# Packing two heads' random-feature angles into the 128 rows of a second attention, with sine and cosine as separate activations

**Trace summary.** One profiled execution on the slowest core, in us unless ns is written; L12 is line 12 of the kernel. 1 busy time (PEld: TensorE's weight loads), 2 busy tenths in 40 slices (PEclk: granted clock), 3 DMA queues, 4 the chain that ended last, 5 costly groups with the idle time before them and its releaser, 6 DMA issues.

```text
span 372.9 us, 10592 instructions
## 1 busy us (share of the span) xinstructions
PE 326.1 (87%) x4224; PEld 275.3 (74%) x4239; DVE 212.8 (57%) x728; ACT 164.8 (44%) x406; POOL 187.4 (50%) x86
## 2 busy tenths in 40 slices
PE   4999999999986998897998999678787699999884
PEld 3878898788876998887988488455565597887662
DVE  1653224355337565454566640557878668788875
ACT  1146424454323444443454224898882345444440
POOL 0010860200303869899978510392144608879953
PEclk9999999999999999999999779999999689999998
DMA  7999920000000588889561283000001158989623
GB/s 262 426 405 428 425 104 2 31 0 2 28 0 31 179 302 323 346 327 347 205 260 53 82 320 134 0 5 4 2 33 33 56 156 292 302 287 299 250 69 120
DMA packets 15881, 64.59 MB, mean 173 GB/s; under 512 B 2912, under 2 KB 8032, under 8 KB 11104
## 3 DMA queue, kind: packets, MB, share of 16 engines
q1 hardware_dynamic: 14304, 59.83, 43.2%
q0 software_dynamic: 1536, 4.20, 3.5%
HBM read 54.65 MB, written 9.37 MB: 172 GB/s over the span
## 4 chain that ended last, share of the span: by engine, by line
PE 59%; DVE 11%; POOL 8%; DMA 7%; ACT 7%; issue 6%; POOLq 0%; SPq 0%; ACTq 0%; DVEq 0%
PE ps L548 8%; PE ps L911 8%; PE ps L913 6%; PE ps L912 6%; POOL area_q L1126 6%; DMA wslot<-blob_dram 4%; PE ps L555 4%; PE ps L606 4%; PE ps L583 4%; PE ps L1586 4%; DVE area_a L1455 3%; PE ps L1234 3%; PE ps L567 2%; ACT area_a L1432 2%; POOL area_y L703 2%
## 5 line engine op out<-in xcount | busy, mean ns | idle before, releaser
L911 PE MATMUL ps<-xeT,wslot 128*128 128x0 bf16 (+1 forms) x384 | 72.2, 227 | 14.3 <-POOL area_q L1126 4.9
L912 PE MATMUL ps<-xeT,wslot 128*128 128x0 bf16 (+1 forms) x384 | 71.8, 226 | 0.0
L1126 POOL TENSOR_TENSOR area_q<-wslot 128x4096 bf16<-128x4096 f32 x8 | 56.1, 7014 | 23.1 <-DMA wslot<-blob_dram 23.1
L1132 POOL TENSOR_TENSOR area_w<-wslot 128x2048 bf16<-128x2048 f32 x16 | 57.6, 3602 | 3.5 <-DMA wslot<-blob_dram 3.5
L911 PEld LDWEIGHTS ps<-xeT,wslot 128*128 128x128 bf16 x384 | 38.7, 101 | 21.2 <-issue 9.5
L913 PE MATMUL ps<-xeT,area_q 128*128 128x0 bf16 (+1 forms) x256 | 46.2, 224 | 0.0
L911 PE MATMUL ps<-hid,wslot 128*128 128x0 bf16 (+1 forms) x256 | 45.0, 221 | 0.2
L912 PE MATMUL ps<-hid,wslot 128*128 128x0 bf16 (+1 forms) x256 | 44.8, 220 | 0.0
L913 PE MATMUL ps<-hid,area_w 128*128 128x0 bf16 (+1 forms) x256 | 44.8, 220 | 0.0
L1126 POOL TENSOR_TENSOR area_w<-wslot 128x2048 bf16<-128x2048 f32 x8 | 28.8, 3601 | 31.0 <-DVE area_q L1287 20.3
L1000 DVE TENSOR_TENSOR ps<-act_g,ps 128x160 f32<-128x160 f32 x64 | 21.0, 328 | 34.7 <-ACT act_g L958 32.6
(11 more groups left out here) (191 smaller groups left out, 743.3 us busy)
## 6 DMA issues: line engine op xcount, KB each, us to landing
wslot<-blob_dram SPq DMA_DIRECT2D x24, 1024.0 KB, 6.7
wslot<-blob_dram SPq DMA_DIRECT2D x8, 2048.0 KB, 8.1
slots_dram<-hid SPq DMA_DIRECT2D x8, 544.0 KB, 11.1
xe<-slots_dram SPq DMA_DIRECT2D x14, 128.0 KB, 4.9
slots_dram<-ye SPq DMA_DIRECT2D x14, 128.0 KB, 5.0
area_x<-x_dram SPq DMA_DIRECT2D x4, 384.0 KB, 6.3
area_w<-wq_dram SPq DMA_DIRECT2D x1, 1024.0 KB, 9.1
area_w<-wk_dram SPq DMA_DIRECT2D x1, 1024.0 KB, 10.9
```

Of the source, the lines that this page charges most:

```text
L911: nc.tensor.matmul(out, w_high[:, s, high_at:high_at + P], x_high, start=first, stop=False)
L912: nc.tensor.matmul(out, w_high[:, s, high_at:high_at + P], x_low, start=False, stop=False)
L1126: nc.gpsimd.tensor_tensor(w_low1[L][:, s, :], wslot[:, s, 0:SECOND[L]], w_high[:, s, 0:SECOND[L]], ALU.subtract).then_inc(main[L].low1_rea ...
L1132: nc.gpsimd.tensor_tensor(w_low2[:, s, :], wslot[:, s, o:o + KF * D], w_high[:, s, o:o + KF * D], ALU.subtract).then_inc(main[L].low2_read ...
```

**Old kernel.**

- time, median of 3: 371.45 us (368.13 to 375.49)
- profiled execution: its own time: 374.7 us
- its span: 372.9 us
- TensorE matmul busy: 326.1 us (87%)
- VectorE busy: 212.8 us (57%)
- ScalarE busy: 164.8 us (44%)
- GpSimd busy: 187.4 us (50%)
- second attention, first rounding to last sine: starts at 235.2 us, last sine starts at 281.3 us

**Computes.**

```python
def _phi(x, rf, m):
    norms_sq = jnp.sum(x * x, axis=-1, keepdims=True)
    proj = jnp.einsum('bhtd,md->bhtm', x, rf)
    scale = jnp.exp(-norms_sq * 0.5) / math.sqrt(m)
    return jnp.concatenate([jnp.cos(proj), jnp.sin(proj)], axis=-1) * scale
...
Qf = _phi(Q, rf, m)
Kf = _phi(K, rf, m)
KV = jnp.einsum('bhnd,bhnv->bhdv', Kf, V)
QKV = jnp.einsum('bhnd,bhdv->bhnv', Qf, KV)
K_sum = jnp.sum(Kf, axis=2)
Z = jnp.maximum(jnp.einsum('bhnd,bhd->bhn', Qf, K_sum)[..., None], 1e-06)
out = (QKV / Z).transpose(0, 2, 1, 3).reshape(B, T, D)
return out @ wo.T
```

**Change tried.** The 64 angles of two heads now share the 128 rows, so that one bank of angles holds four heads, queries and keys, and a step has one bank in place of two. There is one rounding and one subtraction per step. The sine is taken of the remainder, and the cosine, in a second activation, of the remainder's absolute value with a quarter turn as bias; VectorE makes that absolute value by clearing the sign bit. The two constant matmuls that added the quarter turn are gone. The product of features now adds a sine part and a cosine part in PSUM, with 64 rows each. Angles use three banks in place of four, and the product two in place of one. The sine of step n-1 is now taken after the rounding of step n. The weights of queries and keys keep their own order of heads.

```diff
@@ -122,7 +120,7 @@
         x_sb = area_x[:, 0:NT * KP * P].rearrange("p (t c n) -> p t c n", t=NT, c=KP)
         tokw = area_x[:, NT * KP * P:].rearrange("p (c n) -> p c n", c=KP)
         qkv_odd = area_x[:, 0:QKV0]
-        feat = area_x[:, 0:H1 * 2 * P].rearrange("p (h j n) -> p h j n", h=H1, j=2)
+        feat = area_x[:, 0:4 * 2 * 4 * P].rearrange("p (u f a j n) -> p u f a j n", u=4, f=2, a=2, j=2)
 
         area_w = sb("area_w", [P, 3 * KD * F0 + KF * D])
         wq0, wk0, wv0 = (area_w[:, n * KD * F0:(n + 1) * KD * F0].rearrange("p (k f) -> p k f", k=KD)
...
@@ -165,9 +163,9 @@
         o = 2 * 4 * P
         v1 = area_a[:, o:o + NT * D].rearrange("p (t d) -> p t d", t=NT)
         vt = area_a[:, o + NT * D:o + NT * D + 3 * 4 * P].rearrange("p (b n) -> p b n", b=3)
-
-        quarter = sb("quarter", [P, P], BF16)
-        ones_row = sb("ones_row", [P, 4 * P], BF16)
+        o += NT * D + 3 * 4 * P
+        va = area_a[:, o:o + 2 * 4 * P].rearrange("p (b n) -> p b n", b=2)
+
...
@@ -1287,7 +1285,7 @@
                 ins = nc.vector.tensor_copy(vs1[:, t, :, DH1], ks)
             ins.then_inc(vs_ready, 1)
 
-        F_BANK = (1, 2, 6, 4)
+        F_BANK = (1, 2, 6)
         A_BANK = 3
         BLOCKS = [slice(b * BLOCK, (b + 1) * BLOCK) for b in range(NB)]
         HALF = P // 2
@@ -1298,12 +1296,11 @@
 
 
             for n in range(4 * NT):
-                yield "angles", 2 * n
-                yield "angles", 2 * n + 1
+                yield "angles", n
                 if n == 4 * NT - 1:
                     yield "onT", NT - 2
-                yield "sin", 2 * n
-                yield "sin", 2 * n + 1
+                if n:
+                    yield "sin", n - 1
                 if n == 0:
                     yield "values", 0
                 if n >= 3:
@@ -1318,6 +1315,7 @@
                         yield step, (n - behind) // 4
 
             end, last = 4 * NT - 1, NT - 1
+            yield "sin", end
             yield "out", last - 1
             yield "sums", end - 2
             yield "kernel", end
@@ -1351,36 +1349,36 @@
 
         def attn1_pe(pe):
             pe.wait_ge(rfs_ready, 1)
-            pe.wait_ge(filled, 4)
             pe.wait_ge(v_ready, NT)
             for step, n in order1():
                 if step == "angles":
                     if n % 2:
                         continue
 
-                    t, j = n // 8, n % 8
-                    if n >= 4:
-                        pe.wait_ge(F_taken, n - 2)
-                    halves = [(F_BANK[(n + b) % 4], slice(b * HALF, (b + 1) * HALF)) for b in range(2)]
-                    for bank, r in halves:
-                        nc.tensor.matmul(ps[:, bank, :], quarter[r, :], ones_row[r, :], start=True, stop=False)
+                    t, c = n // 4, n % 4 // 2
+                    if n >= 2:
+                        pe.wait_ge(F_taken, 2 * (n - 2) + 1)
                     for a in range(2):
-                        for bank, r in halves:
-                            mm = nc.tensor.matmul(ps[:, bank, a * 2 * P:(a + 1) * 2 * P], rfs[r, SLOT[2 * (j % 4) + a] % HT, :],
-                                                  qkT1[r, t, j // 4, :, :], start=False, stop=(a == 1))
+                        for b in range(2):
+                            r = slice(b * HALF, (b + 1) * HALF)
+                            mm = nc.tensor.matmul(ps[:, F_BANK[(n + b) % 3], a * 2 * P:(a + 1) * 2 * P], rfs[r, a, :],
+                                                  qkT1[r, t, c, :, :], start=True, stop=True)
                             if a == 1:
                                 mm.then_inc(F_full, 1)
                 elif step == "kernel":
-                    g = n % 4
                     if n == 0:
                         pe.wait_ge(qks_ready, 1)
-                    pe.wait_ge(feat_ready, 2 * n + 2)
+                    pe.wait_ge(feat_ready, n + 1)
                     if n:
                         pe.wait_ge(A_taken, n)
-                    for a in range(4):
-                        for b in BLOCKS:
-                            mm = nc.tensor.matmul(ps[b, A_BANK, a * BLOCK:(a + 1) * BLOCK], feat[:, 4 * g + a, 1, b],
-                                                  feat[:, 4 * g + a, 0, b], start=True, stop=True)
+                    for a in range(2):
+                        for f in range(2):
+                            for b in BLOCKS:
+                                for j in range(2):
+                                    r = slice(j * HALF, (j + 1) * HALF)
+                                    mm = nc.tensor.matmul(ps[b, A_BANK + j, a * BLOCK:(a + 1) * BLOCK],
+                                                          feat[r, n % 4, f, a, 1, b], feat[r, n % 4, f, a, 0, b],
+                                                          start=(f == 0), stop=(f == 1), tile_position=(r.start, b.start))
                     mm.then_inc(A_full, 1)
                 elif step == "sums":
                     t, g = n // 4, n % 4
@@ -1392,7 +1390,7 @@
                     for a in range(4):
                         hd = 4 * g + a
                         for b in BLOCKS:
-                            mm = nc.tensor.matmul(ps[b, 5, hd * (DH1 + 1):(hd + 1) * (DH1 + 1)], am[b, n % 2, a, :],
+                            mm = nc.tensor.matmul(ps[b, 5, hd * (DH1 + 1):(hd + 1) * (DH1 + 1)], am[b, n % 2, a % 2, a // 2, :],
                                                   vs1[b, t, hd, :], start=True, stop=True,
                                                   tile_position=(b.start, b.start))
                     mm.then_inc(av_done, 1)
@@ -1429,15 +1427,18 @@
                     act.wait_ge(F_full, n + 1)
                     if n >= 3:
                         act.wait_ge(feat_ready, n - 2)
-                    nc.scalar.activation(vt[:, n % 3, :], ps[:, F_BANK[n % 4], :], ACT.Identity,
+                    nc.scalar.activation(vt[:, n % 3, :], ps[:, F_BANK[n % 3], :], ACT.Identity,
                                          bias=const[:, C_ROUND:C_ROUND + 1]).then_inc(whole_ready, 1)
                 elif step == "sin":
-                    act.wait_ge(F_taken, n + 1)
-                    if n >= 8:
-                        act.wait_ge(A_full, n // 2 - 3)
-                    j = n % 8
-                    nc.scalar.activation(feat[:, 2 * j:2 * j + 2, :, :].rearrange("p a b n -> p (a b n)"),
-                                         vt[:, n % 3, :], ACT.Sin, scale=-SIN_SCALE).then_inc(feat_ready, 1)
+                    act.wait_ge(F_taken, 2 * n + 1)
+                    if n >= 4:
+                        act.wait_ge(A_full, n - 3)
+                    sine, cosine = (feat[:, n % 4, f].rearrange("p a j n -> p (a j n)") for f in range(2))
+                    nc.scalar.activation(sine, vt[:, n % 3, :], ACT.Sin, scale=-SIN_SCALE)
+                    act.wait_ge(F_taken, 2 * n + 2)
+
+                    nc.scalar.activation(cosine, va[:, n % 2, :], ACT.Sin, scale=-TWO_PI,
+                                         bias=const[:, C_TURN:C_TURN + 1]).then_inc(feat_ready, 1)
                 elif step == "onT":
                     act.wait_ge(oT_full, n + 1)
                     nc.scalar.copy(oT[:, 0:KD, :].rearrange("p k n -> p (k n)"), ps[:, 0, 0:D]).then_inc(oT_ready, 1)
@@ -1445,21 +1446,26 @@
                     transpose_act(act, 3, n, RT_BANK[n])
 
         def attn1_dve(dve, st):
-            image = const[:, C_IMAGE:C_IMAGE + BLOCK].unsqueeze(1).to_broadcast([P, 4, BLOCK])
+            image = const[:, C_IMAGE:C_IMAGE + BLOCK].unsqueeze(1).unsqueeze(1).to_broadcast([P, 2, 2, BLOCK])
 
             for step, n in order1():
                 if step == "values":
                     values1_dve(dve, st)
                 elif step == "angles":
                     dve.wait_ge(whole_ready, n + 1)
-                    nc.vector.scalar_tensor_tensor(vt[:, n % 3, :], vt[:, n % 3, :], ROUND, ps[:, F_BANK[n % 4], :],
+                    nc.vector.scalar_tensor_tensor(vt[:, n % 3, :], vt[:, n % 3, :], ROUND, ps[:, F_BANK[n % 3], :],
                                                    ALU.subtract, ALU.subtract).then_inc(F_taken, 1)
+                    dve.wait_ge(F_taken, 2 * n + 1)
+                    if n >= 2:
+                        dve.wait_ge(feat_ready, n - 1)
+                    nc.vector.tensor_scalar(va[:, n % 2, :].bitcast(I32), vt[:, n % 3, :].bitcast(I32), 0x7FFFFFFF, None,
+                                            ALU.bitwise_and).then_inc(F_taken, 1)
                 elif step == "kernel":
                     dve.wait_ge(A_full, n + 1)
                     if n >= 2:
                         dve.wait_ge(av_done, n - 1)
-                    nc.vector.tensor_tensor(am[:, n % 2, :, :],
-                                            ps[:, A_BANK, 0:4 * BLOCK].rearrange("p (a n) -> p a n", a=4),
+                    nc.vector.tensor_tensor(am[:, n % 2],
```

(38 more changed lines are left out.)

**Estimate beforehand.** The prediction took ScalarE's rounding and sine, with stops for TensorE, to set the stage's pace: 31 + 13 + 1.5 = 45.5 us against 46.6, the rest only shifted. It gave 370.5 us, range 362.5 to 377.

**After the run.** Change in run time: +4.9%.

The changed kernel is slower: 390.45 us (median of 5 runs, 386.33 to 390.58) against 375.49 us (368.13 to 378.67) for the kernel before. The ratio is 1.049, 95% interval 1.045 to 1.054. The profiled execution took 386.33 us, with a span of 384.7 us (before: 374.7 and 372.9). Ratios here compare the faster executions of each kernel alone (so 1.049 is not 390.45 / 375.49), while the traces of the kernel before and of three experiments are of slower ones.

A forecast was written before the change was run, and what follows sets the result against it.

The forecast's parts named there:

- ScalarE's saved work: Second attention: 16 roundings and 32 sines, about 31 us, replace 64 activations on ScalarE; by busy time alone 9 us would go.
- Work gives way to stops: Second attention: once per pair of steps ScalarE stands still for one product and one set of angles, seven times.
- The size of a stop: Second attention: product 0.7 us, angles 1.06 us, with signalling about 1.9 us; seven make 13 us, transposes add 1 to 2.
- The clock as the unlikely way out: TensorE idle in stops, its clock falls from 1.00 to 0.50: +10 us, 381 us; chance of slower by over 2% 0.13.
- VectorE has slack: Second attention: VectorE loses 16 subtractions of 0.68 us, gains 16 cheaper ones, and has slack.
- let everything behind the stage shift as it was: Behind the second attention's activations: the tail of the stage and the feed-forward only shift, as they are.

**Why the prediction was wrong.**

The forecast was 370.5 us, within 2% of before; the measured time was 390.45 us, 1.049 of the kernel before. For the stage, from the first rounding to the last sine or cosine, the forecast added up 31 us of activations, 13 us of stops and 1.5 us of transposes to 45.5 us. The trace has 30.4 us of busy time, 26.0 us of waits for TensorE and 3.8 us of waits for VectorE: 60.2 us.

**ScalarE's saved work: right.** The forecast was 9 us less busy time in the second attention. It was 9.5 us (39.96 to 30.43 us busy in the stage). By the sum of durations it was 7.5 us (39.7 to 32.2), for a cosine took 712 ns where the forecast took a sine's 630.

**Work gives way to stops: right in kind.** The forecast said that TensorE would make the next angles only behind a product that waits for the cosine just finished, so that ScalarE stands once per pair of steps. The trace has these seven stops. Moving only TensorE's angles ahead of the product in the changed kernel took the rounding's wait from 14.5 to 0.9 us; putting them behind the product in the kernel before, with nothing else changed, made that one slower by 10.2%.

**The size of a stop: wrong, the step that failed.** The forecast took 1.9 us per stop, from durations at full clock, and so 13 us for seven, plus 1 to 2 us for transposes: 14.5 us. The stops came to 26.0 us. That the rounding's own waits add up to just 14.5 us is chance, for 11.5 us of the same stops stand ahead of it, at the copies of transposes: with these copies moved behind the rounding, the rounding alone waited 25.9 us in seven stops, 3.7 us each. A stop with no transposes was 2.98 us: product 0.89 us, angles 2.08 us, at a clock that was 0.50 for most of the stage. The angles of the seven stops took 13.5 us in all, and at full clock, 1.13 us each, they would have been 5.6 us shorter. The seven products took 6.0 us, 1.1 us more than the forecast's 0.7 us each. The other 4.8 us or so stand with the transposes; in two of the stops TensorE also had an output projection to do, 2.07 us each at half clock, which the forecast left out.

**The clock as the unlikely way out: wrong in chance and in price.** The forecast named a clock falling to half as the strongest way to a slower kernel, with 381 us and a chance of 0.13 for all slower cases. But the stops that it took for sure are what leaves TensorE standing: the kernel before with only its order changed fell from 1.00 to 0.61. A stop and its clock should have been one term. The stops are not all of it: the kernel before without its constant matmuls and with no new stop had 0.87, and the changed kernel with half of ScalarE's idle time repaired away 0.70 to 0.78. The forecast also let everything behind the stage shift as it was; the stretch from there to the feed-forward took 17.7 us against 14.4, with 217 recorded matmuls against 150, and one output projection at 2.05 us against 1.11.

**"VectorE has slack": wrong.** The absolute value takes 0.43 us alone, but beside GpSimd's casts four took 2.30 to 3.34 us, each ending about 0.3 us after a cast, some 9.7 us in all. ScalarE waited 3.6 us for them directly. With the first seven written to PSUM instead, they took 0.69 us each, with or without a cast beside them, and the kernel took 1.030 of before where the changed kernel took 1.049. The forecast looked at how busy VectorE was and not at what the instruction shares with GpSimd, which was casting at that time in the trace of before.

**The causes together.** From the first rounding to the end the changed kernel took 155.0 us against 137.7. ScalarE saved 9.5 us of work and stood idle 23 us more in the stage, and 3.9 us came behind the stage. The main cause is the order, with the half clock that comes with it: 26.0 of ScalarE's 29.8 idle us are waits for TensorE, which has a product that needs its cosine in the same step, and the next angles queued behind it. The blocked absolute value is the second. The two do not add up, and single repairs do not rank them: of the 17.3 us, angles ahead brought 4.8, the absolute value in PSUM 6.6, both 6.8, and the product a step later 0.5 alone, but 3.3 on top of both, with ScalarE's idle time down from 23.7 to 14.4 us. With angles ahead, the product a step later, the absolute value in PSUM, the copies behind the rounding and a product moved forward at the end, the kernel took 375.1 us, 1.008 of before. Two runs that had angles ahead, the absolute value in PSUM and useless matmuls, with a clock near 0.9 but the product not moved, took 380.2 and 383.0 us, so the clock alone is not the cause. How much it would give back without filler was not isolated, and neither was whether the 64-row matmuls are a cost of their own.

**What to carry to other kernels.**

Where engines follow one list in order, count for every result how many steps lie between the one that makes it and the one that waits for it; here a change that saved ScalarE a quarter of its work took away the one step between them, and the saving turned into waits. Price a new stop of TensorE at half clock too, and not only at the durations of an unbroken stretch: the angles took 2.08 us in five of seven stops here and 1.03 us in the kernel before. And before a SBUF to SBUF instruction is put on VectorE, see in the trace whether GpSimd works at that time; a result that goes to PSUM escaped it here.

**What was not expected of the hardware.**

- The busy share of TensorE did not tell its clock, for at half clock the same matmuls are busy for longer. The kernel before had 35.6 us of matmul in 46.8 us (76%) at a clock of 1.00; the changed kernel with angles ahead of the product and the absolute value in PSUM had 41.5 us in 53.8 us (77%) at 0.61. The second of these rows is:

```profile
234.80:288.60 53.80, 41.54 (x1462) 31.12 (x1463) 33.42 (x99) 30.09 (x54) 20.29 (x10) 0.61 0.03 8
```

- Matmuls of no use raised the clock (0.64 to 0.87, 0.61 to 0.88 and 0.91) and won no time that could be measured; added to the best repaired order they raised it from 0.70 to 0.85 and cost time (375.1 to 382.2 us).
- The product with 64 rows each on two halves of the array spent 0.65 us on 64 recorded weight loads at full clock, and the product with all 128 rows 0.35 us on 32; with the matmuls, 0.76 and 0.46 us. Twice the matmuls, of 32 columns each, took nearly twice the time, so for these the halves gave next to no gain.
- The cosine activation took 712 ns and the sine 622 ns, for the same 128x512 elements; the cosine has a bias per row. Whether that is the reason was not tried alone.
